# Graph layers on one core: eleven of the 49 adjacency blocks left out of the build in layer 1, and the rows between the two networks made in another order

## The edit

In layer 1 only 38 blocks are built, stored and multiplied. The last 11 blocks are made as in layers 2 and 3, out of 94 chunks of gathered rows of x, two chunks at a visit, 47 visits spread over the builds of blocks 4 to 22; the ring for the gathered rows has 4 chunks. The counting of edges for the nodes of those blocks, which used the build's data, has gathers and ScalarE instructions of its own. `to_rows` and `layer_norm` give way to one unrolled pipeline over 25 teams of two tiles: x is turned to features and added there, one product with the weights centred in advance gives the centred row and its projections together, and a scaling by the row's deviation ends it. The load of x for it is issued earlier, and a memset of the attention's sums moves from VectorE to GpSimd.

```diff
-    DENSE = HI - HI * 11 // 49
+    DENSE = (HI - HI * 11 // 49) // 2 * 2
     SPARSE_FROM = DENSE * P
     NCH = -(-E * (N - SPARSE_FROM) // (N * CHUNK)) + 4
     FIRST_CH = CH - NCH
+    BUILT = DENSE // 2
+    COUNTED = NSUPER - BUILT
+    FIRST_RING = 4 if DENSE >= 32 else 2
+    RING_FROM = DENSE - 1 - FIRST_RING * J
+    TAIL_FROM = RING_FROM - 2 * COUNTED
     SUM_FROM = SPARSE_FROM - BLK
     NSUM = N + WIN - SUM_FROM
     RING = 8
...
+        first_rows = cut(RING_FROM * P, FIRST_RING, J, P, of=mid)
+        first_in, tail_in = [sem(f"first_in{k}") for k in range(FIRST_RING)], sem("tail_in")
+        first_mark = cut(NCH * J, 4, J, WIN, of=scratch)
...
+        TURN_AT = 14
+        VISITS = -(-NCH // 2)
+        VISIT_FROM, VISIT_END = 4 * PER_BLOCK, (RING_FROM + 2) * PER_BLOCK
+        VISIT_AT = [VISIT_FROM + v * (VISIT_END - VISIT_FROM) // VISITS for v in range(VISITS)]
...
+
+                def chunks_of(v):
+
+                    return range(2 * v, min(2 * v + 2, NCH))
+
+                def mark_visit(dve, v):
+
+                    for c in chunks_of(v):
+                        after(dve, summed, c - 3)
+                        here = first_mark[:, c % 4]
+                        nc.vector.tensor_tensor(here, bcast(iota_win, 1, J), bcast(dst_rel[:, FIRST_CH + c, :], 2, WIN),
+                                                ALU.is_equal).then_inc(hot, 1)
+                    for c in chunks_of(v):
+                        here = first_mark[:, c % 4]
+                        dve.wait_ge(hot, c + 1)
+                        nc.vector.tensor_tensor(here, here, bcast(sparse_weight[:, c, :], 2, WIN), ALU.mult
+                                                ).then_inc(marked, 1)
+
+                def add_visit(dve, v):
+
+                    for c in chunks_of(v):
+                        base = load_base(FIRST_CH + c, SUM_FROM)
+                        dve.wait_ge(summed, chunks_of(v)[-1] + 1)
+                        after(dve, added, c)
+                        here = mid[:, bass.ds(base, WIN)]
+                        bank_of = product_bank[(VISIT_AT[v] // PER_BLOCK + 1) % 2]
+                        nc.vector.tensor_tensor(here, here, bank_of[:, c % 2 * WIN:(c % 2 + 1) * WIN], ALU.add
+                                                ).then_inc(added, 1)
+
+                def sum_visit(pe, v):
+
+                    b = VISIT_AT[v] // PER_BLOCK
+                    after(pe, saved, b - 2)
+                    after(pe, added, 2 * v)
+                    for c in chunks_of(v):
+                        k = c % FIRST_RING
+                        pe.wait_ge(first_in[k], LAND * (c // FIRST_RING + 1))
+                        pe.wait_ge(marked, c + 1)
+                        for j in range(J):
+                            ins = nc.tensor.matmul(product_bank[(b + 1) % 2][:, c % 2 * WIN:(c % 2 + 1) * WIN],
+                                                   first_rows[:, k, j, :], first_mark[:, c % 4, j, :],
+                                                   start=(j == 0), stop=(j == J - 1))
+                        ins.then_inc(summed, 1)
...
+                def PAIRS_FREE(s):
+
+                    return 0 if s == 2 else (s - 3) * PER_SUPER + TURN_AT
+
+                def VISIT_FREE(v):
+
+                    back = v - FIRST_RING // 2
+                    return 1 if back < 0 else VISIT_AT[back]
+
+                def gather_visit(pool, v):
+
+                    for c in chunks_of(v):
+                        after(pool, summed, c - FIRST_RING + 1)
+                        gather_chunk(pool, idx_all[:, FIRST_CH + c, :], first_rows[:, c % FIRST_RING],
+                                     first_in[c % FIRST_RING], table, P)
...
+                def last_product(pe, b):
+
+                    after(pe, saved, b - 1)
+                    n = count_of(b)
+                    nc.tensor.matmul(product_bank[b % 2][:, 0:n], w0[:, layer, :], mid[:, nodes_of(b)],
+                                     start=True, stop=True).then_inc(product, 1)
...
-                                for b in range(HI):
-                                    sp.wait_ge(group_saved, min(PER_BLOCK * (b + 1), NGROUP))
+                                for b in range(DENSE):
+                                    sp.wait_ge(group_saved, PER_BLOCK * (b + 1))
                                     sp.dma_start(adjacency[b], place[b % PLACES].rearrange("p h d -> p (h d)")
                                                  ).then_inc(place_out[b % PLACES], 16)
-                                    if b == HI // 2:
+                                    if b == 1:
                                         sp.wait_ge(weight_clear, 1)
...
-                                for s in range(2, NSUPER):
+                                for s in range(2, BUILT):
                                     pool.wait_ge(stage_turned, s - 1)
                                     gather_pairs(pool, s)
+                                    if s == 2:
+                                        for i in range(COUNTED):
+                                            pool.indirect_dma_start(
+                                                out=tail_dst[:, i, :], out_offset=None, in_=dst_words,
+                                                in_offset=bass.IndirectOffsetOnAxis(
+                                                    ap=pair_start[:, BUILT + i:BUILT + i + 1], axis=0)
+                                            ).then_inc(tail_in, 16)
+                                    for v in range(VISITS):
+                                        if PAIRS_FREE(s) <= VISIT_FREE(v) < PAIRS_FREE(s + 1):
+                                            gather_visit(pool, v)
+                                for v in range(VISITS):
+                                    if VISIT_FREE(v) >= PAIRS_FREE(BUILT):
...
+                                for q in range(DENSE * PER_BLOCK // PER_BATCH):
                                     s, c = divmod(q, P // BATCH)
+                                    if q == VISIT_FROM // PER_BATCH - 2:
+                                        dve.wait_ge(weight_in, 16 * WEIGHT_LOADS)
+                                        dve.wait_ge(sum_set, 1)
+                                        mark_visit(dve, 0)
+                                        mark_visit(dve, 1)
+                                    for v in range(VISITS):
+                                        if VISIT_AT[v] // PER_BATCH + 2 == q:
+                                            add_visit(dve, v)
+                                            if v + 2 < VISITS:
+                                                mark_visit(dve, v + 2)
                                     build_batch(dve, q)
...
+                                        if g in VISIT_AT:
+                                            sum_visit(pe, VISIT_AT.index(g))
+                                        if g < DENSE * PER_BLOCK:
                                             q, turn = divmod(g, PER_BATCH)
                                             if turn == 0:
...
+                                for b in range(DENSE, HI):
+                                    last_product(pe, b)
...
-        def to_rows(xn):
...
-                        with dve.Fori(0, BITERS) as i:
-                            for s in range(BS):
-                                b = i * BS + s
-                                dve.wait_ge(turned, b + BS + 1)
-                                dve.wait_ge(res_landed[s], i * 16 + 16)
-                                nc.vector.tensor_tensor(xn[0:TILE, bass.ds(2 * b, 2), :],
-                                                        bank[s][0:TILE, 0:2 * P].rearrange("p (t d) -> p t d", t=2),
-                                                        slot_x[0:TILE, s], ALU.add).then_inc(added, 1)
-                                dve.wait_ge(added, b + BS + 1)
-                                for t in range(2):
-                                    nc.vector.bn_stats(
-                                        stats[0:TILE, bass.ds(2 * b + t, 1), :].rearrange("p b s -> p (b s)"),
-                                        xn[0:TILE, bass.ds(2 * b + t, 1), :].rearrange("p t d -> p (t d)"))
-
...
+        TEAM = 2
+        NTEAM = -(-HI // TEAM)
+        PACKED = P + ROW + HEADS
+        centred = cut(0, PACKED, of=scratch)
+        summed_turned = cut(0, 3, TEAM * P)
+        packed_rows = cut(3 * TEAM * P, 4, TEAM, PACKED)
+
+        def rows_and_scores():
...
+                        nc.vector.tensor_scalar(centred[:, 0:P], ident[:, :], -1.0 / P, None, ALU.add).then_inc(centre_set, 1)
+                        fold_norm(dve, 2, LAYERS - 1, NWIDE, var_ready, std_ready, chain, folded)
+
+                        def add_x(g):
+
+                            dve.wait_ge(x_turned, g + 1)
+                            dve.wait_ge(normed, g * TEAM * P // WIDE + 1)
+                            after(dve, product, g - 2)
```

(193 more changed lines are left out.)

184 lines of the change are left out of this document (81 added, 103 removed).

## What the kernel has to compute

```python
def _L0_gnn_ref(h, edges, w, W0s, W1s, ...):
    src, dst = (edges[0], edges[1])
    for i in range(3):
        agg = segment_sum(h[src] * w[:, None], dst, num_segments=N)
        x = h + agg
        x = relu(_bn(x @ W0s[i], ...))
        x = x @ W1s[i]
        x = relu(_bn(x, ...))
        h = _bn(x, ...)
        if i != 2:
            h = relu(h)
    return h

x = _layernorm(x + _L0_gnn_ref(x, edge_index, edge_weight, ...))
x = _layernorm(x + _L1_gnn_ref(x, edge_index, edge_attr_64, ...))   # attention over the edges, 4 heads
```

## Where the time went without the edit

| | |
|---|---|
| median of 3 runs | 4569.68 us (4567.72 to 4573.22) |
| profiled execution, its own time | 4568.94 us |
| its span | 4567.2 us |
| PE busy | 3941.5 us (86%) |
| DVE busy | 2882.6 us (63%) |
| ACT busy | 1964.0 us (43%) |
| POOL busy | 2419.3 us (53%) |

### Profiler output for the unedited kernel

One profiled execution on the slowest core, in us unless ns is written; L12 is line 12 of the kernel. 1 busy time (PEld: TensorE's weight loads), 2 busy tenths in 40 slices (PEclk: granted clock), 3 DMA queues, 4 the chain that ended last, 5 costly groups with the idle time before them and its releaser, 6 DMA issues. The chain is left out here.

```text
span 4567.2 us, 102890 instructions
## 1 busy us (share of the span) xinstructions
PE 3941.5 (86%) x36229; PEld 3628.3 (79%) x36229; DVE 2882.6 (63%) x10455; ACT 1964.0 (43%) x5235; POOL 2419.3 (53%) x2496
## 2 busy tenths in 40 slices
PE   2999999999699997999965888888888888888887
PEld 2899999999699996999953777777777776777776
DVE  5788888888511114111144777777777777777777
ACT  3444444444300003000031666666666666666665
POOL 3201101010177771777702777777777777777775
PEclk6999999999899998999976999999999999999998
DMA  4334343433577773777713333333333333333332
GB/s 145 146 149 169 151 148 150 166 153 144 193 285 290 299 285 144 279 298 288 297 63 83 83 87 84 85 87 84 86 85 85 85 83 84 87 85 87 83 86 61
DMA packets 234969, 665.91 MB, mean 146 GB/s; under 512 B 74098, under 2 KB 173627, under 8 KB 218456
## 3 DMA queue, kind: packets, MB, share of 16 engines
q1 hardware_dynamic: 150328, 488.87, 28.6%
q0 software_dynamic: 80048, 169.85, 14.8%
q10 hardware_dynamic: 4080, 0.54, 0.1%
HBM read 485.58 MB, written 173.48 MB: 144 GB/s over the span
## 5 line engine op out<-in xcount | busy, mean ns | idle before, releaser
L635 POOL DMA_INDIRECT arena<-att_rows,idx_all x1612 | 1556.8, 966 | 567.2 <-issue 490.9
L693 PE MATMUL bank<-arena 128*128 128x128 f32 (+1 forms) x12250 | 1574.2, 281 | 12.0 <-issue 12.0
L693 PEld LDWEIGHTS bank<-arena 128*128 128x128 f32 x12250 | 1448.6, 193 | 12.5 <-issue 12.5
L635 POOL DMA_INDIRECT work<-h_rows,idx_all x752 | 711.3, 946 | 529.9 <-DMA h_rows<-arena 285.5
L1086 ACT COPY arena<-bank 128x392 f32<-128x392 f32 x782 | 380.8, 487 | 609.9 <-PE bank L1002 608.0
L2010 PE MATMUL bank<-work,arena 128*128 128x128 f32 x3224 | 521.0, 311 | 97.0 <-ACT work L1904 92.8
L1002 PE MATMUL bank<-work 128*128 128x100 bf16 x9375 | 531.3, 209 | 67.6 <-DVE work L830 43.6
L2010 PEld LDWEIGHTS bank<-work,arena 128*128 128x128 f32 x3224 | 439.8, 212 | 188.1 <-ACT work L1904 187.3
L1002 PEld LDWEIGHTS bank<-work 128*128 128x128 bf16 x9375 | 484.9, 98 | 91.2 <-DVE work L830 56.6
L830 DVE TENSOR_TENSOR work<-work,scratch 128x1600 bf16<-128x1600 bf16 x588 | 546.8, 986 | 0.0
L775 DVE TENSOR_TENSOR scratch<-scratch,bank 128x32 f32 x188 | 35.5, 189 | 755.8 <-PE bank L784 755.8
(11 more groups left out here) (224 smaller groups left out, 6428.1 us busy)
## 6 DMA issues: line engine op xcount, KB each, us to landing
arena<-adjacency SPq DMA_DIRECT2D x76, 3136.0 KB
adjacency<-arena SPq DMA_DIRECT2D x49, 3136.0 KB
scratch<-in_edge_attr SPq DMA_DIRECT2D x402, 128.0 KB
arena<-att_rows,idx_all POOLq DMA_INDIRECT x1612
work<-h_rows,idx_all POOLq DMA_INDIRECT x752
h_rows<-arena SPq DMA_DIRECT2D x24, 256.0 KB
att_rows<-work SPq DMA_DIRECT2D x25, 128.9 KB
work<-in_x SPq DMA_DIRECT2D x25, 125.0 KB
```

The lines of the kernel that those rows point to most:

```text
L635: pool.indirect_dma_start(out=out_rows[:, j, 0:width], out_offset=None, in_=table, in_offset=bass.IndirectOffsetOnAxis(ap=chunk_idx[:, j:j ...
L693: ins = nc.tensor.matmul(agg_bank[b % 2][:, 0:n], h_nodes[:, i, :], source[:, i, 0:n], start=(i == 0), stop=(i == last))
```

## Timing with the edit

Faster: a run takes 1.1% less time than it did.

The kernel with the change takes 4517.62 us (median of four runs, 4513.49 to 4522.05) against 4571.45 us before on the same chips: a ratio of 0.9885, 95% interval 0.9872 to 0.9898. It is 53.8 us faster; the forecast was 156 us. The execution shown here has a span of 4520.3 us.

A forecast was written before the change was run, and what follows sets the result against it. TensorE was taken to pace the build, with VectorE close behind and GpSimd closer once gathering. Layer 1 gains 241 - 3 - 92 - 25 = 121 us and the rows 35: 4569.7 - 121 - 35 = 4413 us, between 4372 and 4455.

The forecast's parts named there:

- Eleven blocks fewer save 238 us: Layer 1 build, paced by TensorE: eleven blocks fewer save 11 x 21.9 = 241 us, less 3 us for the short last one.
- The sums cost TensorE 92 us, and a block with visits 26.7 us: Layer 1: 94 chunks add 752 TensorE instructions at 0.122 us, 92 us; a block with visits takes 21.9 + 4.8 us.
- GpSimd needs 510 us and about keeps pace: Layer 1: 376 gathers with issue make 470 us, pair gathers 40 us more, against 507 us for 19 blocks on TensorE.
- 25 us for waiting: Layer 1: 25 us allowed for TensorE waiting for rows, the weights' load and the products at the end.
- The rows take 85 us instead of 120: Rows stage: 25 teams at 2.7 us plus 17 us of filling, draining and last stores, 85 us; 35 us gained.
- The strongest way to the other side: Layer 1: a four-chunk ring hiding nothing makes 47 visits cost 752 us, not 117; about 5050 us; chance of slower 0.04.

## Looking back

### Why the prediction was wrong: the direction held, the price of a gather did not

The kernel became 53.8 us faster and not 156 us mainly because a GpSimd gather in layer 1 took 1.19 us in the mean, where 0.945 us was forecast. GpSimd, with no slack left, could not bring the rows in time, and the 19 blocks built beside the gathers took 605 us, not 507.

**Eleven blocks fewer save 238 us.** Held, as far as the blocks that remain show: behind the gathered chunks, the 15 remaining blocks take 804.2 to 1128.8 us, 21.6 us each, against the 21.9 us that the forecast took.

**The sums cost TensorE 92 us, and a block with visits 26.7 us.** Held as TensorE's work: it was busy 99.3 us with them. With half of the gathers left out, and all sums kept, the 19 blocks with visits took 508.9 us, where 19 x 26.7 = 507 was forecast, and the kernel 4424.2 us.

**GpSimd needs 510 us and about keeps pace.** This step failed, and it is the main cause: the 376 gathers of layer 1 took 1.19 us each and 0.30 us of issue, 560 us where 470 was forecast, and the 33 pair gathers among them, which fetch the edges of the nodes to build, 61 us with their issue where 40 was forecast. That makes 621 of the 625 us between the first and the last gather, and GpSimd waited for TensorE for the other 3.6 us. The 19 blocks took 605.0 us. The forecast had priced a gather at 0.945 us, from layer 2, where VectorE has little to do. In the build a gather that runs beside VectorE's bf16 products takes 1.55 us, and one beside no VectorE instruction 0.94. That VectorE causes it was shown by taking two of the three products away: the gathers beside a product fell from 125 to 56, the mean gather to 1.10 us and the kernel from 4517.6 to 4472.0 us. The sign stood in the trace of the kernel before, in its build: the first of the three pair gathers there took 2.12 us in the mean, the other two half of that, as their rows show:

```profile
L234 POOL DMA_INDIRECT scratch<-in_dst,pair_start x23 | 23.0, 1002 | 7.0 <-issue 7.0
L234 POOL DMA_INDIRECT scratch<-in_edge_weight,pair_start x23 | 22.4, 974 | 7.0 <-issue 7.0
```

Of the 25 first ones in that execution 21 lay mostly under VectorE's products, at 2.17 us each; of the 25 second ones 21 lay beside no VectorE instruction, at 0.94 us. The forecast used the first row for its sum without asking why the same kind of instruction took 0.945 us elsewhere.

The Trainium skill, page "SBUF — State Buffer", section "Who interferes with whom", says that VectorE and GpSimd share one pair of SBUF ports, and that a VectorE `tensor_tensor` with both inputs in SBUF contends with GpSimd's reads. The trace agrees as far as it goes: the product, which reads both inputs from SBUF, made a gather 1.55 us instead of 0.94; two shorter comparisons with both inputs in SBUF left it at 0.956 and 0.953 us. The same section of the Trainium skill reports a probe in which a `tensor_tensor` did not stall a transfer, and infers that writing the descriptors does not need what it takes; GpSimd's gathers here were lengthened by one all the same, and the measurement decides. By what part of a gather's work the two meet, no run here shows.

**25 us for waiting.** Mis-sized, by the same cause. TensorE waited 77.9 us for rows. The mean clock granted to it over 200 to 700 us fell from 1.00 to 0.91, and it did 5309 instructions there against 6807 before, but that is not what set the time: with three quarters of the sums taken from TensorE the kernel took 4522.4 us, the same. The 19 blocks took 191.6 us more than before (605.0 against 413.4), for which 92 us and a part of the 25 had been put down, and the four blocks ahead of them ended 10.5 us later (from what, no run here tells). Layer 1 gained 33 us instead of 121.

**The rows take 85 us instead of 120.** The direction held, the size did not: 15 us were gained, not 35. VectorE's first instruction of the stage, a `tensor_scalar` over 128 x 128, ran beside GpSimd's memset and ended with it, after 10.6 us; with the memset one phase earlier it took 0.23 us. A team took 3.3 us, not 2.7: ScalarE took the root of the next team ahead of the scaling of this one, so product, statistics, root, scaling and the turn of the scores followed one another once for every team. With scaling first, a team took 2.81 us. Both together made the kernel 4498.7 us. The Trainium skill, page "SBUF — State Buffer", section "Who interferes with whom", says that the pair is held for a whole instruction and the other side then waits, and names `tensor_scalar` among those that can take it; the 10.6 us beside a memset of 10.57 agree.

**The account.** 156 us were forecast. Layer 1 fell short by 88 us and the rows by 20: 48 us are left, and the spans of the two profiled executions differ by 46.9 us. The strongest way to the other side, a ring that hides nothing, did not come: GpSimd waited 3.6 us for room.

### What to carry to other kernels

Price an instruction at the place where it will run: a GpSimd gather cost 0.945 us beside a quiet VectorE and 1.55 us beside its bf16 products, and a step that then has no slack passes its excess on. When work is moved to an idle engine, add up that engine's time for the window, waits for issue included, and compare it with what the window's present pacemaker needs; a tie, as here 510 against 507 us, is a risk to be given a price and not an allowance of 25 us. In a pipeline over teams, put the instruction that ends the older team ahead of the one that begins the younger on each engine.

### What the runs showed of the hardware that was not expected

- VectorE's bf16 products over two SBUF inputs stretched a GpSimd gather from 0.94 to 1.55 us, and the bf16 comparison of 2048 elements a partition to 1.37 us; the f32 comparison of 128 elements hardly did (0.953 us).
- It works the other way too: a VectorE `tensor_scalar` took 10.61 us while GpSimd's memset of 10.57 us ran, and 0.23 us without it. VectorE's `bn_stats` beside the same memset were not lengthened (8.61 us for 13 of them, 8.62 without).
